# One accumulator instead of two in layer 1 of a two-layer graph network, fewer gathers in the last chunk, shorter blocks between the layers

## What was changed

- Layer 1 has one accumulator. VectorE sums all six groups of products (1,536 numbers per half chunk instead of 1,024), the message has 72 columns, and one matmul per tile replaces two. The skip term's rows move from `acc_b` to the last 32 rows of `acc_a`, and the clearing of `acc_b` goes.
- The last chunk gathers and works on 5 tiles, in both layers; in layer 0 it had 7 gathers and a made tile, in layer 1 8 gathers.
- `mid_block` has 16 linked steps instead of 24.

```diff
-            def gather(i, table, iteration, free, tiles=TILES):
+            def gather(i, table, iteration, free, tiles=TILES, last=False):
...
-                    for t in range(tiles):
+                    for t in range(LAST_TILES if last and j == RING - 1 else tiles):
...
-                groups = [(lhs[0], 0, 0)] if layer == 0 else [(lhs[0], 0, 0), (lhs[1], 128, 1)]
-                for rows, col, _ in groups:
-                    for t in range(TILES):
-                        r = rows(t)
-                        m = r.shape[1]
-                        mm = pe.matmul(ps[0:m, S_BANK + b, col:col + WIN], r, oh(t),
-                                       start=(t == 0), stop=(t == TILES - 1))
+                for t in range(tiles):
+                    r = rows(t)
+                    mm = pe.matmul(ps[0:r.shape[1], S_BANK + b, 0:WIN], r, oh(t),
+                                   start=(t == 0), stop=(t == tiles - 1))
...
-                    here[:, 0:3, :, :, :].rearrange("p m t o i -> p m t (o i)"),
-                    w[:, None, :, 128:192].to_broadcast([P, 3, 4, MUL * MUL]),
-                    qt[:, 2:5, :, None, :].to_broadcast([P, 3, 4, MUL, MUL]), ALU.mult)
-                dve.tensor_tensor(
-                    here[:, 3, :, :, :],
-                    w[:, :, 192:256].rearrange("p t (o i) -> p t o i", i=MUL),
-                    qt[:, 5, :, None, :].to_broadcast([P, 4, MUL, MUL]), ALU.mult).then_inc(prodb_ready, 1)
+                    here[:, 3:6, :, :, :].rearrange("p m t o i -> p m t (o i)"),
+                    w[:, None, :, 192:256].to_broadcast([P, 3, n, MUL * MUL]),
+                    qt[:, 3:6, :, None, :].to_broadcast([P, 3, n, MUL, MUL]), ALU.mult)
...
-                    prod_a[:, b, 4 * h:4 * h + 4, :].rearrange("p t (g i o) -> p g t i o", g=2, o=MUL),
-                    w[:, :, 0:128].rearrange("p t (g i o) -> p g t i o", g=2, o=MUL),
-                    qt[:, 0:2, :, :, None].to_broadcast([P, 2, 4, MUL, MUL]), ALU.mult).then_inc(weights_used, 1)
-                dve.wait_ge(prodb_ready, k + 1)
+                    here[:, 0:3, :, :, :],
+                    w[:, :, 0:192].rearrange("p t (g o i) -> p g t o i", g=3, i=MUL),
+                    qt[:, 0:3, :, None, :].to_broadcast([P, 3, n, MUL, MUL]), ALU.mult).then_inc(weights_used, 1)
+                dve.wait_ge(weights_used, k + 1)
                 dve.tensor_reduce(
-                    msg_b[:, b, 4 * h:4 * h + 4, 0:32].rearrange("p t (g o) -> p g t o", o=MUL),
+                    msgs[:, b, 4 * h:4 * h + n, 0:SUMMED].rearrange("p t (g o) -> p g t o", o=MUL),
                     here, AX, ALU.add).then_inc(reduced, 1)
...
-                    pe.matmul(fin_ps[:, r, :], by_column(staged2[0])[:, r, :], sel_a_s[:, :],
-                              start=True, stop=False)
-                    mm = pe.matmul(fin_ps[:, r, :], by_column(staged2[1])[:, r, :], sel_b_s[:, :],
-                                   start=False, stop=True)
+                    mm = pe.matmul(fin_ps[:, r, :], by_column(staged2)[:, r, :], sel_s[:, :],
+                                   start=True, stop=True)
...
                 link(dve.reciprocal(y, root[:, 0:n]))
-                link(dve.tensor_tensor(t, y, y, ALU.mult))
-                link(dve.tensor_tensor(t, t, v, ALU.mult))
-                link(dve.tensor_scalar(t, t, -0.5, 1.5, ALU.mult, ALU.add))
-                link(dve.tensor_tensor(y, y, t, ALU.mult))
+                link(dve.scalar_tensor_tensor(out=t, in0=y, scalar=-0.5, in1=y, op0=ALU.mult, op1=ALU.mult))
+                link(times_v(t))
+                link(dve.scalar_tensor_tensor(out=y, in0=t, scalar=1.5, in1=y, op0=ALU.add, op1=ALU.mult))
```

More of the change, by code:

```diff
@@ L57 @@
 FIRST_ROWS = 2
-N_PARAMS = 8 + RING
+N_PARAMS = 7 + RING
 EPS = 1e-5
@@ L68 @@
 CENTRED = 4
-MID_LINKS = 24
-MW = 56
+MID_LINKS = 16
+SUMMED = 6 * MUL
+MW = SUMMED + 3 * MUL
 GROUP = 16
@@ L116, in gnn_program @@
         onehot = sb("onehot", [P, 2, TILES, WIN])
-        zero, one = sb("zero", [P, 1]), sb("one", [P, 1])
+        zero, one, eps = sb("zero", [P, 1]), sb("one", [P, 1]), sb("eps", [P, 1])
         dst_x = sb("dst_x", [P, TILES])
@@ L122, in gnn_program @@
         vsh = sb("vsh", [P, TILES, MUL, 3])
-        prod_a = sb("prod_a", [P, 2, TILES, 128])
-        prod_b = sb("prod_b", [P, 2, 4, 4, MUL, MUL])
-        msg_b = sb("msg_b", [P, 2, TILES, MW])
+        flat_a = sb("flat_a", [P, 2 * TILES * P])
+        flat_b = sb("flat_b", [P, 2 * TILES * P])
+        flat_m = sb("flat_m", [P, 7 * P])
         ident = sb("ident", [P, P])
@@ L147, in gnn_program @@
         early_at = -(-o // 2)
-        early = acc_b[:, early_at:early_at + EARLY * TILES * FEAT]
+        early = wide[:, early_at:early_at + EARLY * TILES * FEAT]
         assert early_at + EARLY * TILES * FEAT <= ACC_W
-        iotas = prod_a[:, :, :, :].rearrange("p b t k -> p (b t k)").bitcast(BF16)
+        o = 2 * 6 * 4 * MUL * MUL
+        prods = wide[:, 0:o].rearrange("p (h g t o i) -> p h g t o i", h=2, g=6, t=4, i=MUL)
+        msgs = wide[:, o:o + 2 * TILES * MW].rearrange("p (b t k) -> p b t k", b=2, k=MW)
+        iotas = flat_a[:, :].bitcast(BF16)
         iota_p = iotas[:, 0:P * QUAD].rearrange("p (j t) -> p j t", t=QUAD)
@@ L297, in block_columns @@
             return tile[:, bass.ds(b * BR, BR), :]
-        assert BLOCK <= CHUNK and 2 * BLOCK <= NR * FEAT
+        assert BLOCK <= CHUNK and BLOCK <= NR * FEAT
         staged1 = ef[0:FEAT + 1, 0:BLOCK]
         flat_hn = hn[:, :, :].rearrange("p r f -> p (r f)")
-        staged2 = [flat_hn[:, 0:BLOCK], flat_hn[0:96, BLOCK:2 * BLOCK]]
+        staged2 = flat_hn[:, 0:BLOCK]
         mid_ps = ps[:, W_BANK, 0:BR * (FEAT + 1)].rearrange("p (r f) -> p r f", f=FEAT + 1)
@@ L311, in taken, with is_last, landed1, landed2 @@
             return TILES - 1 if alone else TILES
-        def landed1(i, alone):
+        def is_last(i, j, iterations):
+            return isinstance(i, int) and i == iterations - 1 and j == RING - 1
+        def landed1(i, alone, j):
             first_table = GATH * EARLY_ITERS
             if alone:
-                return 16 * taken(True) * i + (first_table + GATH * A_ITERS - 16 * taken(True) * (A_ITERS - 1))
+                skipped = 16 * (MADE - LAST_TILES) if is_last(i, j, REG_ITERS) else 0
+                return 16 * taken(True) * i + (
+                    first_table + GATH * A_ITERS - 16 * taken(True) * (A_ITERS - 1) - skipped)
             return GATH * i + (first_table + GATH)
-        def landed2(i):
-            return GATH * i + (landed1(REG_ITERS - 1, True) + GATH)
+        def landed2(i, j):
+            skipped = 16 * (TILES - LAST_TILES) if is_last(i, j, ITERS) else 0
+            return GATH * i + (landed1(REG_ITERS - 1, True, j) + GATH - skipped)
+        def half_tiles(c, h):
+            return min(4, tiles_of(c) - 4 * h)
+        def tiles_of(c):
+            return LAST_TILES if isinstance(c, int) and c == CHUNKS - 1 else TILES
         def number(i, j):
@@ L477, in _ @@
             gather(A_ITERS - 1, table1, A_ITERS + EARLY_ITERS, beside(A_ITERS - 1), taken(True))
-            with pool.Fori(0, REG_ITERS - A_ITERS - 1) as i:
+            last = REG_ITERS - A_ITERS - 2
+            with pool.Fori(0, last) as i:
                 gather(i, table1, i + (EARLY_ITERS + 1 + A_ITERS), alone(i), taken(True))
+            gather(last, table1, ITERS - 1, alone(last), taken(True), True)
             pool.wait_ge(table2_out, 16 * BLOCKS)
             over_iterations(pool, lambda i: gather(
-                i, table2, i + ITERS, lambda c, j: wait(pool, d_ready, c - RING + 1)))
+                i, table2, i + ITERS, lambda c, j: wait(pool, d_ready, c - RING + 1),
+                last=isinstance(i, int) and i == ITERS - 1))
         @block.scalar
@@ L586, in mid_block @@
             def mid_block(b):
-                for k in range(2):
-                    act.wait_ge(root_asked, 2 * b + (2 + k))
-                    act.activation(root[:, 0:BR], stat[:, 1, 0:BR], ACT.Sqrt).then_inc(root_given, 1)
+                act.wait_ge(root_asked, 2 * b + 2)
+                act.activation(root[:, 0:BR], stat[:, 1, 0:BR], ACT.Sqrt).then_inc(root_given, 1)
+                act.wait_ge(root_asked, 2 * b + 3)
+                act.activation(root[:, 0:BR], stat[:, 3, 0:BR], ACT.Sqrt, bias=eps[:, 0:1]).then_inc(root_given, 1)
                 act.wait_ge(mid_go, b + 1)
@@ L653, in coefs @@
                 c = RING * i + j
-                act.wait_ge(gathered[j], landed2(i))
+                act.wait_ge(gathered[j], landed2(i, j))
                 act.wait_ge(sh_in[j], 16 * (i + 1))
                 wait(act, weights_used, 2 * c - 2)
-                for t in range(TILES):
-                    act.activation(q[:, j % 2, t // 4, 1:5, t % 4, :],
+                for t in range(tiles_of(c)):
+                    act.activation(q[:, j % 2, t // 4, 2:6, t % 4, :],
```

(91 more changed lines are left out.)

104 lines of the change are left out of this document (40 added, 64 removed).

## The computation

```python
h = relu(layernorm(x))
x = x + L0(h)          # relu(segment_sum(h * norm_src, by dst) * norm_dst @ weight + bias)
h = relu(layernorm(x))
x = x + L1(h)
# L1, per edge e; s = h[:, :8], v = h[:, 8:].reshape(n, 8, 3); sh0, sh1 = edge_sh[:, 0], edge_sh[:, 1:4]
w = (relu(edge_feat @ W1 + b1) @ W2 + b2).reshape(e, 4, 8, 8)      # w_000, w_011, w_101, w_110
m0 = 0.25 * (einsum('ei,eio->eo', s[src] * sh0, w_000) + C110 * einsum('eim,em,eio->eo', v[src], sh1, w_110))
m1 = 0.25 * (einsum('ei,em,eio->eom', s[src], sh1, w_011) + einsum('eim,eio->eom', v[src] * sh0, w_101))
out = segment_sum([m0, m1], by dst) + skip(h)
```

## Baseline

| | us |
|---|---|
| median of 3 runs (4076.54 to 4078.82) | 4077.63 |
| the profiled execution | 4077.13 |
| its span in the profile | 4075.3 |

### Its profile

The page is one execution under the profiler, slowest core; times in us unless marked ns, Lnnn a source line. Parts: engine busy times, 40 slices in busy tenths (PEclk is TensorE's granted clock), DMA queues, the critical chain, the costliest instruction groups (busy, mean ns, idle before and its releaser), DMA issues.

```text
span 4075.3 us, 83504 instructions
## 1 busy us (share of the span) xinstructions
PE 3129.2 (77%) x20394; PEld 2295.6 (56%) x20395; DVE 2654.8 (65%) x5732; ACT 1927.4 (47%) x6691; POOL 3040.3 (75%) x3210
## 2 busy tenths in 40 slices
PE   5654444468787877777788888888888889888888
PEld 4544444444444443343566676666677677676676
DVE  8995444455555554444577777777777777777776
ACT  3314444433333333333655555555555555555554
POOL 7767777777777777777677777777777777777775
PEclk9996555578888888898899999999999999999998
DMA  2022111111111111111111111111111111111111
GB/s 56 14 44 50 39 39 39 40 29 23 23 23 23 23 23 22 22 22 21 29 29 29 29 30 29 29 29 29 29 29 31 29 29 29 29 29 30 29 29 18
DMA packets 244963, 119.58 MB, mean 29 GB/s; under 512 B 148880, under 2 KB 226065, under 8 KB 244817
## 3 DMA queue, kind: packets, MB, share of 16 engines
q0 software_dynamic: 102528, 52.70, 9.1%
q1 hardware_dynamic: 131625, 48.99, 5.3%
q10 hardware_dynamic: 10768, 17.44, 1.3%
HBM read 113.94 MB, written 4.92 MB: 29 GB/s over the span
## 4 chain that ended last, share of the span: by engine, by line
POOL 55%; issue 24%; DVE 9%; PE 6%; ACT 2%; DVEq 2%; DMA 1%; POOLq 1%; SPq 0%; ACTq 0%
POOL g L448 55%; DVE acc_b L971 4%; PE ps L723 2%; PE ps L757 1%; PE ps L745 1%; ACT onehot L555 1%; DMA g<-table,idx 1%; PE ps L791 1%; ACT acc_b L637 0%; DVEq L971 0%; ACT onehot L562 0%; DVE hid L1108 0%; DVE ps L1105 0%; DVE prod_a L1085 0%; DVE prod_a L1076 0%
## 5 line engine op out<-in xcount | busy, mean ns | idle before, releaser
L448 POOL DMA_INDIRECT g<-table,idx x2980 | 2825.1, 948 | 937.0 <-issue 903.1
L555 ACT ACTIVATE onehot<-iota_all,dst_rel 128x68 f32<-128x68 f32 x3320 | 845.5, 337 | 721.1 <-DVEq L1149 624.0
L847 PE MATMUL ps<-w_s,hid 128*128 128x256 f32 x3328 | 888.1, 418 | 259.4 <-ACT hid L646 210.4
L847 PEld LDWEIGHTS ps<-w_s,hid 128*128 128x128 f32 x3328 | 663.4, 208 | 427.3 <-DVE prod_a L1287 221.0
L658 ACT ACTIVATE q<-g,sh 128x32 f32<-128x32 f32 x1664 | 375.5, 308 | 852.5 <-DMA g<-table,idx 852.5
L757 PE MATMUL ps<-split_s,prod_a 128*128 128x512 bf16 x1736 | 573.6, 415 | 36.9 <-DVE prod_a L1076 34.8
L1292 DVE TENSOR_REDUCE msg_b<-prod_b 128x128 f32<-128x1024 f32 x416 | 502.5, 1208 | 0.0
L723 PEld LDWEIGHTS ps<-onehot,prod_a 128*128 128x128 f32 x3328 | 388.8, 192 | 85.9 <-issue 79.2
L723 PE MATMUL ps<-onehot,g 128*33 128x68 f32 x2880 | 262.3, 259 | 222.1 <-issue 169.7
L723 PE MATMUL ps<-onehot,prod_a 128*128 128x68 f32 x3328 | 417.9, 279 | 6.5 <-DVEq L1311 6.5
L1262 DVE TENSOR_TENSOR vsh<-g,sh 128x192 f32<-128x192 f32 x208 | 81.8, 393 | 503.1 <-ACT q L661 502.0
(11 more groups left out here) (132 smaller groups left out, 3165.5 us busy)
## 6 DMA issues: line engine op xcount, KB each, us to landing
g<-table,idx POOLq DMA_INDIRECT x2980
ef<-edge_t SPq DMA_DIRECT2D x208, 128.0 KB
ef<-src_rows ACTq DMA_DIRECT2D x27, 512.0 KB
prod_a<-src_rows SPq DMA_DIRECT2D x124, 64.0 KB, 2.9
idx<-src_chunks SPq DMA_DIRECT2D x416, 4.0 KB
g<-x_rows,idx POOLq DMA_INDIRECT x224
sh<-sh_chunks SPq DMA_DIRECT2D x208, 16.0 KB
table<-hn ACTq DMA_DIRECT2D x5, 320.0 KB, 3.6
```

The lines of the kernel that those rows point to most:

```text
L448: pool.indirect_dma_start(out=g[:, j, t, 0:FEAT], out_offset=None, in_=table, in_offset=bass.IndirectOffsetOnAxis(ap=idx[:, j, t:t + 1], a ...
L555: ins = act.activation(onehot[:, b, t, :], iota_all[:, 0:WIN], ACT.Square, scale=-1.0, bias=dst_rel[:, bass.ds(c * TILES + t, 1)])
L847: mm = pe.matmul(w_ps[h][:, t, :], hid[:, h, P * t:P * t + P], w2_s[:, :], start=True, stop=True)
```

## A guess before measuring

GpSimd's gathers were taken to set the pace, about 10 us per chunk of eight. Savings of 6.2 + 2 + 8.4 = 16.6 us, less 1.5 us for stretched gathers, took 4077.6 to 4062.5 us, range 4057 to 4068.

## Measured

| | before | after |
|---|---|---|
| median, us | 4077.59 (8 runs) | 4058.28 (8 runs, 4056.59 to 4060.23) |
| span in the profile, us | 4075.3 | 4056.8 |

A forecast was written before the change was run, and what follows sets the result against it.

The forecast's parts named there:

- VectorE's longer sums fit its slack: Layer 1, per chunk: VectorE takes 1.2 to 1.4 us more, less 0.2 us, within about 2.3 us of slack.
- VectorE as the pacer of the whole layer: Layer 1: VectorE's chunk grows by 2.4 us, passing 10 us by 0.1; 21 us over 208 chunks, near 4083 us; slower: 0.05.
- TensorE's saved matmuls are worth nothing in the long stage: Layer 1's long stage stays at GpSimd's pace, so fewer matmuls save nothing; TensorE's busy share drops from 87% to some 65%.
- Five gathers and the change of layers: Five gathers fewer at 1.25 us save 6.2 us; fewer linked steps and segment-sum tiles between layers save about 2 us.
- 8.4 us after the last gather has landed: Kernel's end: scaling 0.7 us, second half 1.2, segment sum 3.9, selection matmuls 1.9, add and copy 0.7 us saved.
- 1.5 us lost to gathers stretched by a busier VectorE: GpSimd's gathers: 1.5 us taken off the saving because a busier VectorE makes gathers longer.

## Looking back

### Why the prediction held, and where its sum did not

The change took 4077.6 to 4058.3 us; 4062.5 us was forecast, from a sum of 16.6 us saved less 1.5 us. The time lies near the low end of the forecast range of 4057 to 4068. The main cause was named rightly: layer 1 goes at the pace of GpSimd's gathers, 8 in 10.02 us, so the change pays only by five gathers fewer and by work taken from the places where GpSimd waits or has finished. Without the eighth gather of each chunk the kernel took 3855.9 us. With the padding of the last chunk put back it took 4067.1 us, and the five tiles alone, with two accumulators, took 4067.2 us. Of the 18.5 us between the two profiled executions, 4.7 lie ahead of layer 1's first gather, 6.4 in the stretch of its gathers and 7.4 behind the last one.

- **VectorE's longer sums fit its slack: held.** They were forecast to cost 1.2 to 1.4 us per chunk, less 0.2 us, against 2.3 us of waiting. The wait fell to 0.97 us. With one more product per chunk (0.86 us) the kernel took 4056.5 us, with two more (1.73 us) 4221.6 us, so the slack that is left is real and about 0.95 us. The rival, VectorE as the pacer of the whole layer, did not come about, but more than half of its room is spent.
- **TensorE's saved matmuls are worth nothing in the long stage: held.** The gaps between layer 1's gathers sum to 506.8 us before and, at the same number of gathers, 506.8 us with the padding of the last chunk put back, so nothing but the gathers' own length changed there. TensorE's busy share in layer 1 fell from 87% to 77% and not to the forecast 65%, while its granted clock fell from 0.96 to 0.84 and the weights' matmul grew from 419 to 489 ns.
- **Five gathers and the change of layers: the number held, in part by luck.** Layer 1's first gather starts 4.7 us earlier; two gathers (2.5 us) and about 2 us of shorter work were forecast. But the store of the table starts 6.5 us earlier: the last block of nodes fell from 9.98 to 8.35 us and the last segment sum of layer 0 from 2.02 to 1.34 us. 1.8 us are given back between the store and the first gather (2.4 us before, 4.2 us after).

  That delay is 2.4 us in both kernels whose last chunk has 8 tiles and 3.8 to 4.2 us in all six with 5, and the traces show what comes between. The store's 144 DMA packets land within 0.4 us of each other in the two kernels with 8 tiles. In the six others 135 do, and the last nine follow 1.2 to 1.6 us later, right after a 16 KB packet of a queue that the profile lists as "instruction" has ended (after: that packet 1952.30 to 1953.74, the nine 1953.79 to 1954.18). Why it comes just then was not tried and stays open.
- **8.4 us after the last gather has landed: each part held, the path did not.** Five tiles scaled instead of eight save 0.66 us, VectorE's work on the last chunk 1.28 us, the segment sum 4.21 us (from 5.68 to 1.47), the selection matmuls 1.87 us, the add and the copy 0.41 us: together 8.4 us, as forecast. But the sum took it that the end still hangs on the last gather. VectorE reaches the last chunk's rows 2.1 us after they are ready, the chain leaves GpSimd five gathers earlier, and 6.3 us are left. VectorE had waited 4.68 us for these rows. Three gathers fewer (3.8 us), a shorter scaling (0.66 us) and a faster landing (1.05 us) bring them 5.5 us sooner, so the five tiles alone already make it 1.5 us late; its longer sums add the rest.

  The faster landing came by luck, as a term that the sum did not have. From the start of the last gather to the scaling of its rows it is 4.34 us before and 3.29 us after; the cause was not tried. So the stretch behind the last gather is 7.4 us shorter. The five tiles alone save 5.9 us there and the kernel with the padding put back 4.4 us, in sum 2.9 us more than both together, because both shorten the same segment sum.
- **1.5 us lost to gathers stretched by a busier VectorE: the step that failed.** The gathers became shorter. From the first to the end of the last, layer 1 took 6.4 us less, where three gathers are 3.8 us, so their pace gave 2.6 us instead of costing 1.5 us. What stretches a gather is not how busy VectorE is but which instruction is running on it when the gather begins.

  Of the timeline's gathers between 2200 and 3800 us, 74 of 1276 took 0.97 us or more before: 62 beside the product of two SBUF operands that finishes a chunk's messages, and 12 beside the copies that stage a block for the output. Their excess over 0.944 us sums to 8.0 us. After, with one staging copy instead of two, it is 68 beside the product and 1 beside the copy, 5.8 us. The cause was put to the test in the other direction: one copy of 0.42 us more per chunk cost 21.3 us, while a product of 0.95 us that reads PSUM cost nothing.

  Over the whole of layer 1 the excess fell by the 2.6 us: 1.9 us beside the staging copies, 0.7 us beside products of two SBUF operands. The first part goes with the one accumulator: it is 1.9 us with the padding put back too, and five tiles alone gave nothing of it. The second is luck of timing: it was 1.4 us less with the padding put back and 1.1 us more with the five tiles alone. These are single executions, and executions of one kernel differ by up to 3.6 us.

  The timing can be read from the traces. VectorE's first product on a chunk's rows has two SBUF operands as well, yet none of the 165 gathers beside it was stretched before: 160 of them had begun when it began. With the one more product per chunk VectorE's work shifted, and 17 of that kernel's 30 stretched gathers stood beside it. In the eight traces, 579 gathers began when such a product or copy had been running for at least 0.045 us and had at least 0.127 us to go. All of them took longer by that remainder less 0.127 us, to within 0.03 us.

The Trainium skill, "SBUF — State Buffer", section "Who interferes with whom", says that VectorE and GpSimd share a port pair that copies in a two-port mode lock, and that a VectorE instruction with two SBUF inputs contends with a GpSimd instruction that reads SBUF. The trace agrees on which instructions collide: 62 + 12 of 74 stretched gathers before, 68 + 1 of 69 after. The same section says that the loser blocks fully, and the trace agrees: a copy of 0.42 us had 0.29 us to go when a gather began, and the gather grew from 0.94 to 1.10 us, by those 0.29 us less 0.13.

### What to carry to other kernels

Where one engine issues without a gap, price a change by the issues it removes and by the work on the open stretches at both ends, and price the other engines by the slack that is left: here it was read off VectorE's wait for data (0.97 us per chunk) and confirmed by one product more (nothing) and two more (163 us). Two savings at the end of a kernel don't add up where both shorten the same instructions (here 2.9 us of one segment sum), and a row that comes sooner helps only as far as the engine that takes it is free (here it came 2.1 us late). Look at what kind of instruction runs beside the pacing engine and when it starts, not only at its length: 0.42 us of copying per chunk, hidden in VectorE's slack, cost 21 us.

### What the runs showed of the hardware

- A gather of GpSimd takes 0.94 us and its issue 0.30 us, with VectorE busy for 370 us of 500 as for 469. It takes longer, 0.97 to 1.20 us, where a VectorE copy from SBUF to SBUF or a VectorE product of two SBUF operands is already running when it begins: by what is left of that instruction, less 0.127 us (579 gathers of eight traces, within 0.03 us). With a copy added to each chunk, 65 of 161 gathers beside that copy and 78 of 158 beside the product that finishes the messages were so stretched; of some 780 with no copy and no product of two SBUF operands beside them, none was.
- With fewer matmuls in layer 1, TensorE's granted clock fell from 0.96 to 0.84 and the mean weights' matmul rose from 419 to 489 ns. Without the eighth gather of each chunk, at 2,271 matmuls in 500 us for 2,042, the clock was 0.94. The number of matmuls does not order it alone: with VectorE's two more products it was 0.87 at 1,900 matmuls.
- Of a 64 KB store from ScalarE's queue the last nine of 144 packets landed 1.2 to 1.6 us behind the rest in the six kernels in which a 16 KB packet of the profile's instruction queue ran beside it, and with the rest in the two others.
